# Scaling of the first normalisation on ScalarE, and transfers around the projection in another order

**Profile.** One profiled execution on the slowest core, in us unless ns is written; L12 is line 12 of the kernel. 1 busy time (PEld: TensorE's weight loads), 2 busy tenths in 40 slices (PEclk: granted clock), 3 DMA queues, 4 the chain that ended last, 5 costly groups with the idle time before them and its releaser, 6 DMA issues.

```text
span 1619.9 us, 30595 instructions
## 1 busy us (share of the span) xinstructions
PE 1363.3 (84%) x12032; PEld 659.3 (41%) x12032; DVE 1074.9 (66%) x3162; ACT 742.6 (46%) x1204; POOL 242.9 (15%) x294
## 2 busy tenths in 40 slices
PE   6888589999999999999999999997930059999990
PEld 4454123333333333332333333321820059999980
DVE  4467467878777778777777787750789933333335
ACT  2333346456556556456456455565410023444444
POOL 3223100000000000000000000000400024444435
PEclk9998889999999999999999999999965579999995
DMA  6874912312212212212212200001778029989868
GB/s 184 262 228 159 260 64 50 77 57 60 68 57 62 65 57 64 63 57 64 64 57 64 64 5 6 9 8 30 237 272 276 0 84 248 252 237 261 232 167 318
DMA packets 157167, 196.35 MB, mean 121 GB/s; under 512 B 29440, under 2 KB 117504, under 8 KB 155936
## 3 DMA queue, kind: packets, MB, share of 16 engines
q1 hardware_dynamic: 147808, 181.81, 36.5%
q0 software_dynamic: 9216, 12.59, 3.9%
HBM read 149.75 MB, written 48.75 MB: 123 GB/s over the span
## 4 chain that ended last, share of the span: by engine, by line
PE 69%; DVE 13%; ACT 6%; DMA 4%; SPq 3%; issue 3%; POOL 2%; ACTq 0%; POOLq 0%; DVEq 0%
PE banks L1329 14%; PE banks L1318 13%; PE banks L1276 13%; PE banks L1503 12%; PE banks L1290 5%; ACT probs L749 5%; PE banks L1518 3%; DVE dump L923 3%; DVE top_i L1063 2%; DVE top_v L1060 2%; DVE logits L1067 2%; PE banks L1436 2%; PE banks L1250 2%; DVE mpart L927 2%; DMA q_split<-parts 1%
## 5 line engine op out<-in xcount | busy, mean ns | idle before, releaser
L749 ACT ACTIVATE probs<-banks 128x1024 f32<-128x1024 f32 (+3 forms) x640 | 538.4, 893 | 435.9 <-PE banks L1290 319.5
L923 DVE CUSTOM_DVE_ANT_0 dump<-banks,bq 128x512 f32<-128x512 f32 (+3 forms) x896 | 520.6, 630 | 143.7 <-PE banks L1318 141.6
L1318 PE MATMUL banks<-K,Q 96*128 96x512 bf16 (+3 forms) x1280 | 438.4, 353 | 40.0 <-DMA Q<-row_max 20.7
L1276 PE MATMUL banks<-Q,K 99*128 99x512 bf16 (+3 forms) x1280 | 404.3, 351 | 14.7 <-ACT probs L749 11.5
L1329 PE MATMUL banks<-probs,Vs 128*32 128x512 f32 (+3 forms) x2560 | 300.2, 541 | 0.2 <-ACT probs L749 0.2
L1318 PEld LDWEIGHTS banks<-K,Q 96*128 96x128 bf16 x1280 | 124.3, 98 | 342.9 <-DVE mpart L923 156.0
L927 DVE TENSOR_REDUCE mpart<-banks 128x1 f32<-128x512 f32 (+3 forms) x384 | 190.0, 551 | 76.8 <-PE banks L1318 76.2
L1503 PE MATMUL banks<-xgT,w 128*128 128x128 f32 x1536 | 195.4, 286 | 1.2 <-DVE xgT L1122 1.2
L1276 PEld LDWEIGHTS banks<-Q,K 99*128 99x128 bf16 x1280 | 121.7, 98 | 177.3 <-ACT probs L749 106.4
L1503 PEld LDWEIGHTS banks<-xgT,w 128*128 128x128 f32 x1536 | 186.3, 198 | 9.6 <-issue 9.6
L808 ACT ACTIVATE hid<-banks,b_c 128x128 f32<-128x128 f32 x384 | 109.4, 368 | 152.2 <-PE banks L1503 152.2
(11 more groups left out here) (138 smaller groups left out, 1072.5 us busy)
## 6 DMA issues: line engine op xcount, KB each, us to landing
w<-L_ffn_W SPq DMA_DIRECT2D x48, 1024.0 KB, 6.6
bq<-bias_wide SPq DMA_DIRECT2D x8, 2048.0 KB, 8.4
w<-L_ffn_W SPq DMA_DIRECT2D x48, 256.0 KB, 9.7
v_groups<-v_st SPq DMA_DIRECT2D x8, 1024.0 KB, 8.4
Vs<-v_groups SPq DMA_DIRECT2D x8, 1024.0 KB, 5.7
q_split<-parts SPq DMA_DIRECT2D x48, 128.0 KB
k_split<-parts SPq DMA_DIRECT2D x48, 128.0 KB
Q<-q_split SPq DMA_DIRECT2D x32, 192.0 KB, 3.0
```

The source lines that it names most:

```text
L749: nc.scalar.activation(probs[:, kt % 2, half, :, q0:QB], ps[:, 2 * half:2 * half + 2, q0:QB], ACT.Exp).then_inc(s["exp_done"], 1)
L923: V.tensor_tensor_reduce(out=dump[:, place, 0:width], in0=bank[:, 0:width], in1=bq_of[p][:, h, col:col + width][:, ::-1], scale=1.0, scala ...
L1276: last = mm(ps[:, h, q0:QB], lhsT=Ks[p][0:ROWS + MROWS, h, kt * P:(kt + 1) * P], rhs=Qs[p][0:ROWS + MROWS, h, qb * QB + q0:(qb + 1) * QB], ...
L1318: mm(ring_bank(g, (t, h))[:, 0:(hi - lo) * P], lhsT=Qs[p][0:ROWS, h, i * P:(i + 1) * P], rhs=Ks[p][0:ROWS, h, lo * P:hi * P], start=True, ...
```

**Old kernel.**

| What | Value |
|---|---|
| Time, median of 3 runs | 1624.5 us (1624.14 to 1626.89) |
| The profiled execution: its time, its span | 1621.91 us, 1619.9 us |
| Busy: TensorE, VectorE, ScalarE, GpSimd | 84%, 66%, 46%, 15% |
| TensorE busy and granted clock, 146 to 186 us | 36.85 of 40 us, 1.00 |
| TensorE busy and granted clock, 186 to 207 us | 0.30 of 21 us, 0.55 |
| DMA share and rate, 49 to 64 us; 186 to 207 us | 0.82, 266 GB/s; 0.89, 284 GB/s |
| `norm1` in the third stage, one scaling on VectorE (128x256) | 409 ns |
| The last normalisation, one scaling on ScalarE (128x256, scale and bias, L823) | 589 ns |
| ScalarE per pair in the third stage: copies of x1T, atT and logits, root | 1.07, 1.09, 0.74, 0.20 us |

**Reference program.**

```python
# x: (2, 2048, 256), 16 heads of 16; 48 experts, cap = 128 tokens each
def _layernorm(x, axis=-1, eps=1e-05):
    m = jnp.mean(x, axis=axis, keepdims=True)
    v = jnp.var(x, axis=axis, keepdims=True)
    return (x - m) / jnp.sqrt(v + eps)

q = (x @ WQ.T + bQ)...; k = (x @ WK.T + bK)...; v = (x @ WV.T + bV)...
scores = q k^T / sqrt(16) + rel_bias, causal
out = softmax(scores) @ v;  att = out @ WO.T + bO
x = _layernorm(x + att)                      # the first normalisation
vals, idx = jax.lax.top_k((x @ Wr.T).T, cap)  # each expert picks tokens
y = experts(x[idx]) * softmax(vals);  x = _layernorm(x + scatter_add(y, idx))
```

**Modification.** In the first normalisation VectorE computes `shift = -mean * rstd` and ScalarE scales: `x1 = rstd * res + shift`; `res`, `rstd` and `shift` have two buffers. In the projection's loop the stores of a block are issued first and the loads behind them, and the store and the load of the row maxima are apart. Behind the projection chunks 0 and 1 and the query bias of set 1 are loaded ahead of the first group; chunks 2 and 3, the key bias and the values of set 1 inside it; three experts' weights in the third group. GpSimd splits the maxima of block 2 ahead of filling `K1`, and TensorE, not SyncE, waits for that fill.

```diff
@@ def phase(g, hg, p)
                 max_rows(g, p, 2)
                 store_att(g, hg, p, 0)
+                if g == 0:
+                    load_chunk(0, 1, 2)
+                    load_chunk(0, 1, 3)
                 store_att(g, hg, p, 1)
+                if g == 0:
+                    load_bias_k(0, 1)
+                    load_values(0, 1)
+                if g == 2:
+                    for n in range(LOW):
+                        expert_load(sp, n, n)
@@ SyncE, the loop over n = 0..7
                 store_split(n, 0)
+                store_split(n, 1)
+                store_split(n, 2)
+                if n in (4, 6):
+                    store_rows(0, (n - 4) // 2)
+                store_split(n, 3)
+                store_values(n)
+                if n in (4, 6):
+                    load_rows(0, 0, (n - 4) // 2)
                 if 1 <= n <= 4:
                     for j in range(4):
                         sp.wait_ge(split_stored[j], 48 * n)
-                    wait(sp, s["pads"], 1)
                     load_chunk(0, 0, n - 1)
                 if n == 5:
...
                     load_bias_k(0, 0)
                     load_values(0, 0)
-                store_split(n, 1)
-                store_split(n, 2)
-                if n == 4:
-                    max_rows(0, 0, 0)
-                if n == 6:
-                    max_rows(0, 0, 1)
-                store_split(n, 3)
-                store_values(n)
...
             sp.wait_ge(s["bias_stored"], 32)
-            sp.wait_ge(s["pads"], 2)
-
-            for c in range(4):
-                load_chunk(0, 1, c)
+            load_chunk(0, 1, 0)
             load_bias_q(0, 1)
-            load_bias_k(0, 1)
-            load_values(0, 1)
-            for n in range(LOW):
-                expert_load(sp, n, n)
+            load_chunk(0, 1, 1)
             phase(0, 0, 0)
@@ GpSimd
             pool.wait_ge(s["s3_done"], 32)
+            split_max(2)
+            pool.wait_ge(s["msplit"], 12)
             for j in range(4):
                 pool.wait_ge(split_stored[j], 48 * 8)
...
-            pool.wait_ge(s["bias_stored"], 32)
             nc.gpsimd.memset(K1[ROWS:P, :, :].rearrange("p h t -> p (h t)"), 1.0).then_inc(s["pads"], 1)
...
@@ ScalarE
+            def norm1(i):
+                act.wait_ge(s["ln_shift"], i + 1)
+                for u in range(2):
+                    wait(act, x1_stored[u], 16 * i)
+                    wait(act, s["x1_turned"], 2 * i + u - 1)
+                    for v in range(2):
+                        last = nc.scalar.activation(x1[:, u, v], res[:, i % 2, u, v], ACT.Identity,
+                                                    bias=shift[:, i % 2, 2 * u + v:2 * u + v + 1],
+                                                    scale=rstd[:, i % 2, 2 * u + v:2 * u + v + 1])
+                    last.then_inc(s["x1_done"], 1)
...
                 turn_x1(i - 1)
                 turn_attended(i + 1)
                 root(i)
+                norm1(i)
                 keep_logits(i - 1)
             turn_x1(PAIRS - 2)
             root(PAIRS - 1)
+            norm1(PAIRS - 1)
             keep_logits(PAIRS - 2)
             turn_x1(PAIRS - 1)
@@ VectorE, norm1(i)
-                wait(dve, s["x1_done"], 2 * i)
+                wait(dve, s["x1_done"], 2 * i - 2)
...
-                hold(dve, s["ln_stats"], 4 * i + 4, s["dve_passed"])
+                dve.wait_ge(s["ln_stats"], 4 * i + 4)
...
-                for u in range(2):
-                    if not (isinstance(i, int) and i == 0):
-
-                        dve.wait_ge(x1_stored[u], 16 * i)
-                        dve.wait_ge(s["x1_turned"], 2 * i + u - 1)
-                    for v in range(2):
-                        last = V.tensor_scalar(x1[:, u, v], res[:, u, v], mv[:, 2 * u + v, 0:1],
-                                               rstd[:, 2 * u + v:2 * u + v + 1], ALU.subtract, ALU.mult)
-                    last.then_inc(s["x1_done"], 1)
+                V.scalar_tensor_tensor(shift[:, i % 2], mv[:, :, 0], -1.0, rstd[:, i % 2], ALU.mult, ALU.mult
+                                       ).then_inc(s["ln_shift"], 1)
@@ TensorE, group_pe
                         if qb == 0:
                             pe.wait_ge(group_loaded[p], 40 * (g - p) + 80)
+                            pe.wait_ge(s["pads"], p + 1)
```

More of the change, by code:

```diff
@@ L207, in moe_layer @@
             x1_stored0 x1_stored1 acc_copied x1_turned x1_copied lg_ready lg_copied xb_done
-            res_done ln_stats ln_aggr ln_rstd var_done
+            res_done ln_stats ln_aggr ln_rstd ln_shift var_done
             top_step top_moved top_conv top_turned top_sel allmax wexp
@@ L290, in moe_layer @@
         atT = sc("atT", [P, 2, DT, PAIR], F32)
-        res = sc("res", [P, 2, 2, D], F32)
+        res = sc("res", [P, 2, 2, 2, D], F32)
         x1 = sc("x1", [P, 2, 2, D], F32)
@@ L297, in moe_layer @@
         std = sc("std", [P, 4], F32)
-        rstd = sc("rstd", [P, 4], F32)
+        rstd = sc("rstd", [P, 2, 4], F32)
+        shift = sc("shift", [P, 2, 4], F32)
         logits = sc("logits", [P, HALF], F32)
@@ L419, in store_values, with store_rows @@
                     v_st[:, u].rearrange("p g t h e -> p g (t h e)")).then_inc(v_stored[u], 16)
-            def max_rows(g, p, qb):
+            def store_rows(g, qb):
                 unit = NQB * g + qb
@@ L426, in max_rows, with load_rows @@
                              m_rows[:, :]).then_inc(s["mrow_stored"], 16)
+            def load_rows(g, p, qb):
+                unit = NQB * g + qb
                 sp.wait_ge(s["mrow_stored"], 16 * unit + 16)
@@ L430, in max_rows @@
                              ).then_inc(mrow_loaded[qb], 16)
+            def max_rows(g, p, qb):
+                store_rows(g, qb)
+                load_rows(g, p, qb)
             def store_att(g, hg, p, qb):
@@ L637, in _ @@
                 pool.wait_ge(v_stored[u], 16 * 4)
-            pool.wait_ge(s["bias_stored"], 32)
             nc.gpsimd.memset(K1[ROWS:P, :, :].rearrange("p h t -> p (h t)"), 1.0).then_inc(s["pads"], 1)
             pool.wait_ge(s["pads"], 2)
-            for unit in range(2, NQB):
-                split_max(unit)
-            for unit in range(NQB, NQB * GROUPS):
+            for unit in range(3, NQB * GROUPS):
                 split_max(unit)
@@ L785, in _ @@
             root(0)
+            norm1(0)
             for i in range(1, PAIRS - 1):
@@ L1025, in norm1 @@
                     dve.wait_ge(s["xb_done"], 2 * i + u + 1)
-                    V.tensor_tensor(res[:, u], ps[:, 2 + u, :].rearrange("p (v n) -> p v n", v=2), xb[:, u], ALU.add
-                                    ).then_inc(s["res_done"], 1)
+                    V.tensor_tensor(res[:, i % 2, u], ps[:, 2 + u, :].rearrange("p (v n) -> p v n", v=2), xb[:, u],
+                                    ALU.add).then_inc(s["res_done"], 1)
                 for u in range(2):
@@ L1030, in norm1 @@
                     for v in range(2):
-                        V.bn_stats(stats[:, 2 * u + v], res[:, u, v]).then_inc(s["ln_stats"], 1)
-                hold(dve, s["ln_stats"], 4 * i + 4, s["dve_passed"])
+                        V.bn_stats(stats[:, 2 * u + v], res[:, i % 2, u, v]).then_inc(s["ln_stats"], 1)
+                dve.wait_ge(s["ln_stats"], 4 * i + 4)
                 for uv in range(4):
@@ L1037, in norm1 @@
                 dve.wait_ge(s["std_done"], i + 1)
-                V.reciprocal(rstd[:, :], std[:, :]).then_inc(s["ln_rstd"], 1)
+                V.reciprocal(rstd[:, i % 2], std[:, :]).then_inc(s["ln_rstd"], 1)
                 dve.wait_ge(s["ln_rstd"], i + 1)
-                for u in range(2):
-                    if not (isinstance(i, int) and i == 0):
-                        dve.wait_ge(x1_stored[u], 16 * i)
-                        dve.wait_ge(s["x1_turned"], 2 * i + u - 1)
-                    for v in range(2):
-                        last = V.tensor_scalar(x1[:, u, v], res[:, u, v], mv[:, 2 * u + v, 0:1],
-                                               rstd[:, 2 * u + v:2 * u + v + 1], ALU.subtract, ALU.mult)
-                    last.then_inc(s["x1_done"], 1)
+                V.scalar_tensor_tensor(shift[:, i % 2], mv[:, :, 0], -1.0, rstd[:, i % 2], ALU.mult, ALU.mult
+                                       ).then_inc(s["ln_shift"], 1)
             norm1(0)
```

**Forecast.** The prediction took TensorE's progress to set the end in all three places changed. It summed 1624.5 - 20.7 (row maxima wait) - 7 (projection loop) + 2 (last pair) = 1598.8 us, between 1587 and 1608 us.

**Effect.** The edit saved 2.3% of the run time.

The changed kernel takes 1587.55 us (median of 4 runs, 1586.8 to 1591.29) against 1625.7 us (4 runs, 1624.14 to 1627.05): a ratio of 0.977, interval 0.9751 to 0.9789, by the medians 38.2 us less. The profiled execution took 1591.29 us, its span is 1589.3 us.

What follows compares the result with a forecast made beforehand.

Steps and rivals of the forecast that it cites:

- The wait behind the projection: First attention group: TensorE's whole wait for the third query block's row maxima goes, 20.7 us less.
- What held the row maxima: SyncE's queue behind the projection: K1's fill, loads and three experts' weights delay the maxima's store to 196.4 us.
- The order in the projection's loop: Projection: with stores ahead of loads, 1.7 us less in two early blocks, 1 to 2 us in later ones; 7 us.
- The normalisation: Third stage: pair's period holds at 6.40 us, VectorE's relief brings nothing, last pair adds about 2 us.
- The rival: First group's row wait reappears behind moved loads, ScalarE's chain stretches eight periods by 1 us each: 1632 us; slower 0.03.

**Why the forecast had the right direction, and which of its terms were too small.**

The kernel became 38.2 us faster (1625.7 to 1587.55 us); forecast were 26 us (1598.8 us), and the measured time lies half a microsecond inside the lower end of the range, 1587 us. The width of the range holds it, not the sum: both large terms came out almost 6 us short. The main cause is the one named first: in the first attention group TensorE stood 20.7 us until the row maxima of the third block of queries came back through DRAM, and they were late because SyncE, which issues in program order, stored them only behind 36 issues of other loads. With the transfers behind the projection rearranged, and nothing else, the kernel took 1598.0 us against 1624.4 us, 26.4 us less, and the wait was gone from the trace.

**The wait behind the projection, forecast 20.7 us, measured 26.4 us (22 to 31 us by the interval).** The forecast took off TensorE's whole wait for the row maxima, and that mechanism was right. The term left out what stood behind the wait: TensorE came out of it at half clock (granted 0.50 for 8 us), its matmuls over 512 columns 0.43 us apart instead of 0.22 us, and 2.3 us more were won there. The traces show 21.6 us for the wait and these 2.3 us; the rest of the 26.4 us lies within the interval, and no cause of it is shown.

**What held the row maxima.** The forecast listed the fill of a buffer's padding, the loads and three experts' weights without prices. Moving the experts' weights alone gave 11.1 us and left 10.7 us of wait: the store then went out 17 us earlier, but it took 13.4 us instead of 8.1 us until its load could follow, behind the loads for the next group, of which some 6.5 MB were issued ahead of the store and about 3 MB had moved by then. With 17 of their 30 issues put behind the maxima as well, and nothing else changed, no wait was left and the gain was 22.0 us. There the fill still stood ahead of the transfers, so the fill did not have to go for the wait to go; whether it has a part in the 4.4 us between 22.0 and 26.4 us the times don't settle. So it was the queue of loads, the experts' and those of the next group together, counted in time to land and not only in issues. The Trainium skill says on the page "DMA: Bandwidth & Descriptors", section "Two DMAs through the same engine are not ordered", that the issuing engine has to wait for the first transfer's semaphore before it issues one that depends on it. The traces show that wait and its price: between the issues of the store and the load of 12 KB lay 7.6 to 13.4 us behind queued loads.

**The order in the projection's loop, forecast 7 us, measured 12.8 us alone (7 to 14 us by the interval; 13.0 us between the first and the last block's stores in the traces).** The mechanism of this term was in part another than forecast. The projection runs in eight blocks of tokens, 0 to 7. The forecast put the term down to the loads between a block's first store and the others, 1.7 us in two early blocks and 1 to 2 us in each later one that held a blocked load, and took the DMA engines (busy for 0.82) and TensorE's own work to allow no more. Blocks 1 to 3 together became 2.7 us shorter, near the forecast's 3.4 us, though all of it lies in block 1. Blocks 4 to 7 became 10.3 us shorter, and that is where the term is short. With only the loads moved behind the stores the kernel gained 4.3 us (2 to 6 us by the interval). The rest, 8.5 us by the medians, comes from the store and the load of the row maxima being apart, which the forecast gave no price. In one piece, SyncE stands still between the third and the fourth store for 4.6 us in block 4 and 2.1 us in block 6, and each of the two blocks is over 5 us longer. In block 6 the clock adds to it: TensorE waits 3.5 us ahead of the block, comes out at a granted clock of 0.50, and eight matmuls of the projection take 6.1 instead of 3.9 us. With store and load apart it has no such wait there, and the granted clock stays at 1.00. Block 7 gives 2.8 us back, and why was not followed up.

**The normalisation, forecast 2 us of loss, measured 0.9 us with an interval from -1.0 to +4.2 us.** The forecast had the period of a pair unchanged and the last pair longer. That is right as far as the runs can say: the period stayed 6.40 us, TensorE's work fills it, and VectorE's relief from 11 us of scaling turned into waiting for TensorE. The loss is too small for the times; the trace of that part alone has it as 1.9 us, in the last pair's chain, where four scalings on ScalarE take 2.07 us against 1.38 us on VectorE, the shift stands between, and the copy of the logits comes behind them.

**The rival, a wait that reappears in the first group, or each period of a pair stretched by 1 us (1632 us).** Neither happened. The loads moved into the first group were issued between stores of results, and from the second group to the third, in which the experts' weights are now loaded, it is 119.62 us against 119.64 us before. The rival's time was added up too high: it takes the wait as staying and adds 8 us, but leaves out the 7 us that the forecast gave the loop; with them it is some 1625.5 us, as slow as the kernel before.

Alone, the transfers behind the projection gave 26.4 us less, the loop's order 12.8 us less and the normalisation 0.9 us more: 38.3 us less in the sum of the medians, as much as the whole change. That fits parts that stand one behind the other in time and do not overlap, within the several microseconds of their intervals.

**What to carry to other kernels.**

Where one queue issues everything in program order, look for the small transfer that an engine waits for, and count what is issued ahead of it in time to land as well as in issues; put large loads that nobody needs soon behind it. A store, a wait for it and a load that depends on it should be split, with independent issues in between, wherever more stores of the same stage stand behind them. Moving work off an engine that only waits for another brought nothing here, and on the last iteration's chain the slower engine shows.

**What the runs showed of the hardware that was not expected.**

A wait of TensorE costs more than its length: after 20.7 us of standing still it worked at a granted clock of 0.50 from 207 to 215 us, and 2.3 us were lost behind the wait. With the row maxima stored and loaded in one piece in the projection, a wait of 3.5 us was followed by a granted clock of 0.50 too, and 2.3 us were lost on eight matmuls.

An issue on SyncE's queue is not a fixed cost. The loads of set 1 went out at 0.43 to 0.50 us each, mostly, but the six issues of the experts' weights behind them took 15.3 us in the kernel before (181.1 to 196.4 us), up to 5.0 us for one; from 186 to 207 us the DMA engines were busy for 0.89 of the time.

TensorE's first projection does not start alike in all traces: its first eight matmuls over 512 columns took 3.70 us in the kernel before and 6.60 us in the changed one, with no change to the code there. The granted clock reads 1.00 over these matmuls in both (18.8 to 22.6 us and 20.6 to 27.3 us), so it does not show the cause. The first split parts were stored at 25.2 and 29.8 us, and the first block ended 3.6 us later in the changed kernel. So this pair of traces, 30.6 us apart, shows that much less of the gain than it would with equal starts: a lead of 8.1 us at the start of the first group, where the loop's order alone gave 12.8 us. Of the eight kernels' traces four start with 3.70 us and four with 5.08 to 6.64 us, and the two above 6 us were each the slowest run of their kernel. That the start makes the spread between the runs is not shown.
